# Attention on one core: value sums of four units issued as one block, and scores on half the rows without zero padding

## The edit

Each unit's copy of the transposed weights goes to one of four PT buffers. The sums of four units are issued as one block, after the fourth copy and ahead of the next unit's transposes; the four products of one half of the keys follow each other, each on another group of 32 columns of the array and of 32 partitions of PSUM. The scores of a unit were two matmuls over 128 rows with 512 columns, in which K4 held each key head twice, beside zeros; now they are four matmuls over 64 rows with 256 columns, two on the upper and two on the lower half of the rows, and K4 has no zeros. The second matmul of the token mix takes 32 rows instead of 128 with zeros. The clearing of K4 and th at the start falls away.

```diff
--- before.py
+++ after.py
@@ -49,7 +49,7 @@
     att_ps=TT, cen=TT, sq=TT, gn_var=TT, gn_dev=TT, cenr=TT, aT_ps=1, aT=C, attg=1, wo_ps=TT, x1=1,
     xk=1, xr=1, kk_ps=1, relu=1, kk=1, rr_ps=1, rr=1, fv_ps=TT, x2=TT,
     x2T_ps=1, x2T=1, x2T_high=1, q_ps=1, q_hi=1, q_lo=1,
-    sc_ps=AUNITS, neg=AUNITS, pr=AUNITS, pt_ps=AUNITS, pt=AUNITS, pv=AUNITS,
+    sc_ps=AUNITS, neg=AUNITS, pr=AUNITS, pt_ps=AUNITS, pt=AUNITS, pv=SETS,
     ot=SETS, ot_ps=SETS, ot2=SETS, at=SETS,
     oT_ps=1, oT=1, wo1_ps=1, res_b=1, y1=1, var3=1, rstd3=1, yn=1, y_done=1,
 )
@@ -93,12 +93,12 @@
         kT, vT, rT, wT = (sb(n, [P, C, T]) for n in ("kT", "vT", "rT", "wT"))
         g = sb("g", [P, C, T])
         at = sb("at_t", [P, TT, E])
-        th = sb("th_t", [P, 5, T])
+        th = sb("th_t", [P, 2, T])
         hid = sb("hid_t", [P, T])
         s0 = sb("s0", [P, C, HS])
         prev = sb("prev", [P, C, 2])
         vaug = sb("vaug_t", [P, TT, KVH, 2 * HS])
-        K4 = sb("K4", [P, KVH, 2, T], F32R)
+        K4 = sb("K4", [P, KVH, T], F32R)
         stat = sb("stat", [P, TT, 6])
         mv = sb("mv", [P, TT, 2])
         ve = sb("ve", [P, 2 * H])
@@ -109,7 +109,7 @@
         AB = sb("AB", [P, NAB, DH, T])
         S = sb("S", [P, 2, DH, T])
         Q4 = sb("Q4", [P, H // 2, T], F32R)
-        PT = sb("PT", [P, 2, E])
+        PT = sb("PT", [P, 4, 2, E])
 
         ps = ctx.enter_context(nc.psum_tensor("ps", [P, 8, 512], F32))
         tm = {n: ps[:, 2 * i:2 * i + 2, :] for i, n in enumerate("ABCD")}
@@ -291,7 +291,7 @@
                     for h2 in range(2):
                         for part in range(4):
                             at_ = h2 * 64 + part * 16
-                            sp.dma_start(K4[at_:at_ + 16, :, h2, :].bitcast(F32),
+                            sp.dma_start(K4[at_:at_ + 16, :, :].bitcast(F32),
                                          kscr[part % 2].rearrange("(g k) t -> k g t", k=HS)).then_inc(sem["k4_in"], 16)
                 if a is not None:
                     sp.wait_ge(sem["y_done"], count(a, "y_done", 1))
@@ -335,10 +335,8 @@
                                    pattern=[[HS, nh]], channel_multiplier=-1))
             const(gp.affine_select(out=h3, in_=h3, compare_op=ALU.is_ge, fill=0.0, base=HS - 1,
                                    pattern=[[HS, nh], [0, HS]], channel_multiplier=-1))
-            const(gp.memset(th[:], 0.0))
             const(gp.memset(hid[:], 0.0))
             const(gp.memset(vaug[:], 1.0))
-            const(gp.memset(K4[:].bitcast(F32), 0.0))
             pool.wait_ge(s_cst, n[0])
             pool.sem_inc(s_const, 1)
 
@@ -443,7 +441,7 @@
                     if s == 4:
                         act.wait_ge(sem["m1_ps"], count(b, "m1_ps", 2))
                     p = MAA * (s % 4)
-                    sc.activation(th[p:p + MAA, s, :], ps[p:p + MAA, 2 + s // 4, 0:T], ACT.Tanh).then_inc(sem["th"], 1)
+                    sc.activation(th[p:p + MAA, s // 4, :], ps[p:p + MAA, 2 + s // 4, 0:T], ACT.Tanh).then_inc(sem["th"], 1)
                 act.wait_ge(sem["proj_ps"], count(b, "proj_ps", VS + 1))
                 if a is not None:
                     act.wait_ge(sem["q_lo"], count(a, "q_lo", 1))
@@ -484,12 +482,11 @@
                     ins.then_inc(sem["pr"], 1)
                 if 1 <= i <= AUNITS:
                     act.wait_ge(sem["pt_ps"], count(a, "pt_ps", i))
-                    if past(a, "pv", i - 1):
-                        act.wait_ge(sem["pv"], count(a, "pv", i - 1))
-                    sc.copy(PT[:], tm["D"]).then_inc(sem["pt"], 1)
+                    if past(a, "pv", (i - 1) // 4):
+                        act.wait_ge(sem["pv"], count(a, "pv", (i - 1) // 4))
+                    sc.copy(PT[:, (i - 1) % 4, :, :], tm["D"]).then_inc(sem["pt"], 1)
                 if 0 <= i - 2 < AUNITS and (i - 2) % 4 == 3:
-                    if past(a, "pv", i - 1):
-                        act.wait_ge(sem["pv"], count(a, "pv", i - 1))
+                    act.wait_ge(sem["pv"], count(a, "pv", (i - 2) // 4 + 1))
                     if past(a, "at", (i - 2) // 4):
                         act.wait_ge(sem["at"], count(a, "at", (i - 2) // 4))
                     sc.copy(OT, ps[:, 5, :]).then_inc(sem["ot"], 1)
@@ -706,7 +703,7 @@
                         dve.wait_ge(sem["pt_ps"], count(a, "pt_ps", i - 1))
                     dve.sem_inc(s_seen, 1)
                     for h in range(GRP):
-                        sps = tm["AB"[i % 2]][:, h // 2, (h % 2) * T:(h % 2) * T + T]
+                        sps = tm["AB"[i % 2]][:, h % 2, (h // 2) * T:(h // 2) * T + T]
                         ins = vv.tensor_tensor_reduce(
                             out=SM[:, (i + 1) % 2, h, :], in0=sps, in1=mask[:, i // KVH, :], scale=-1.0,
                             scalar=3.0e38, op0=ALU.add, op1=ALU.min, accum_out=nmax[:, i % 2, h:h + 1])
@@ -866,9 +863,10 @@
                     if j >= 2:
                         pe.wait_ge(sem["x5m"], count(b, "x5m", j - 1))
                     pe.wait_ge(sem["th"], count(b, "th", j + 1))
+                    p = MAA * (s % 4)
                     for c in range(C):
-                        ins = mm(fm["CD"[j % 2]][:, c, :], mw2[:, s // 4, c * P:(c + 1) * P], th[:, s, :],
-                                 start=True, stop=True)
+                        ins = mm(fm["CD"[j % 2]][:, c, :], mw2[p:p + MAA, s // 4, c * P:(c + 1) * P],
+                                 th[p:p + MAA, s // 4, :], start=True, stop=True)
                         if c % 2:
                             ins.then_inc(sem["w2_ps"], 1)
 
@@ -933,8 +931,10 @@
                 if past(a, "neg", i - 1):
                     pe.wait_ge(sem["neg"], count(a, "neg", i - 1))
                 for h in range(2):
-                    ins = mm(tm["AB"[i % 2]][:, h, :], Q4[:, 2 * kv + h, qt * P:(qt + 1) * P],
-                             K4[:, kv, :, :].rearrange("p a t -> p (a t)"), start=True, stop=True)
+                    for h2 in range(2):
+                        rows = slice(64 * h2, 64 * h2 + 64)
+                        ins = mm(tm["AB"[i % 2]][:, h2, h * T:(h + 1) * T], Q4[rows, 2 * kv + h, qt * P:(qt + 1) * P],
+                                 K4[rows, kv, :], start=True, stop=True)
                 ins.then_inc(sem["sc_ps"], 1)
 
             def turns(a, i):
@@ -953,17 +953,16 @@
                         ins = nc.tensor.transpose(ps[:, 5, h * P:(h + 1) * P], OT[:, h * P:(h + 1) * P], ident[:])
                     ins.then_inc(sem["ot_ps"], 1)
 
-            def sums(a, i):
-                if 2 <= i < AUNITS + 2:
-                    kv = (i - 2) % KVH
-                    pe.wait_ge(sem["pt"], count(a, "pt", i - 1))
-                    if kv % 4 == 0:
-                        if past(a, "ot2", (i - 2) // 4):
-                            pe.wait_ge(sem["ot2"], count(a, "ot2", (i - 2) // 4))
-                    at_ = 32 * (kv % 4)
-                    for t in range(2):
-                        ins = mm(ps[at_:at_ + 32, 5, :], vaug[:, t, kv, :], PT[:, t, :], start=(t == 0), stop=(t == 1))
-                    ins.then_inc(sem["pv"], 1)
+            def sums(a, n):
+                gs = n % (KVH // 4)
+                pe.wait_ge(sem["pt"], count(a, "pt", 4 * n + 4))
+                if past(a, "ot2", n):
+                    pe.wait_ge(sem["ot2"], count(a, "ot2", n))
+                for t in range(2):
+                    for j in range(4):
+                        ins = mm(ps[32 * j:32 * j + 32, 5, :], vaug[:, t, 4 * gs + j, :], PT[:, j, t, :],
+                                 start=(t == 0), stop=(t == 1))
+                ins.then_inc(sem["pv"], 1)
 
             def body(b, a):
                 if b is not None:
@@ -979,17 +978,14 @@
                         scores(a, i + 1)
                     if b is not None and i == 1:
                         pe.wait_ge(sem["bonus"], count(b, "bonus", 1))
-                    late = i > 3 and i % 4 == 2
                     if a is not None:
+                        if 5 <= i < AUNITS + 2 and (i - 2) % 4 == 3:
+                            sums(a, (i - 2) // 4)
                         turns(a, i)
-                        if not late:
-                            sums(a, i)
                     if b is not None and i == 1:
                         pe.wait_ge(sem["gate"], count(b, "gate", 1))
                     if b is not None and 1 <= i <= UNITS:
                         reduce(b, i - 1)
-                    if a is not None and late:
-                        sums(a, i)
                     if b is not None and i == UNITS + 1:
                         pe.wait_ge(sem["att"], count(b, "att", C))
                         if a is not None:
```

## What the kernel has to compute

```python
q = q.reshape(b, l, KVH, GROUPS, HD).transpose(0, 2, 3, 1, 4)
k = k.reshape(b, s, KVH, HD).transpose(0, 2, 1, 3)
v = v.reshape(b, s, KVH, HD).transpose(0, 2, 1, 3)
scores = jnp.einsum('bkgld,bksd->bkgls', q, k) * scale
scores = scores + encoder_attention_mask[:, :, None, :, :]
attn = jax.nn.softmax(scores, axis=-1)
out = jnp.einsum('bkgls,bksd->bkgld', attn, v)
```

```python
xxx = jnp.tanh((xn + sx * maa_x) @ maa_w1).reshape(b, l, 5, 1, EXTRA_MAA)
xxx = jnp.matmul(xxx, maa_w2).reshape(b, l, 5, E)
```

## The kernel as it stood

| what | value |
|---|---|
| time, median of 3 runs | 1903.07 us (1903.07 to 1903.6) |
| profiled execution: its own time is the span from its first to its last instruction | 1901.6 us |
| TensorE clock granted over it, mean share of 2.4 GHz | 0.943 |
| busy: TensorE matmul (PE) | 1575.9 us, 83% |
| busy: VectorE (DVE) | 1240.9 us, 65% |
| busy: GpSimd (POOL) | 687.6 us, 36% |
| busy: ScalarE (ACT) | 593.9 us, 31% |

### Its profile

One profiled execution on the slowest core, in us unless ns is written; L12 is line 12 of the kernel. 1 busy time (PEld: TensorE's weight loads), 2 busy tenths in 40 slices (PEclk: granted clock), 3 DMA queues, 4 the chain that ended last, 5 costly groups with the idle time before them and its releaser, 6 DMA issues.

```text
span 1901.6 us, 19677 instructions
## 1 busy us (share of the span) xinstructions
PE 1575.9 (83%) x6272; PEld 1026.1 (54%) x6272; DVE 1240.9 (65%) x2648; ACT 593.9 (31%) x1118; POOL 687.6 (36%) x386
## 2 busy tenths in 40 slices
PE   7656889888888889888898888888988888988385
PEld 5534675446655575445754566445755457544232
DVE  2896359853897448963598538974499635985131
ACT  1001224421344124432244223441244322442162
POOL 3561135421453234512354214532355123542001
PEclk9867999999999999999999999999999999999698
DMA  8233242125321262223422253212622234212400
GB/s 317 70 85 56 47 92 78 56 50 87 75 78 39 46 125 65 71 39 69 94 78 56 50 90 74 78 36 49 118 70 73 39 70 93 78 56 39 72 1 11
DMA packets 68928, 136.52 MB, mean 72 GB/s; under 512 B 6865, under 2 KB 46033, under 8 KB 67537
## 3 DMA queue, kind: packets, MB, share of 16 engines
q1 hardware_dynamic: 68816, 135.09, 31.4%
HBM read 116.20 MB, written 18.87 MB: 71 GB/s over the span
## 4 chain that ended last, share of the span: by engine, by line
PE 36%; issue 29%; POOL 16%; DVE 12%; ACT 5%; POOLq 0%; DMA 0%; DVEq 0%; ACTq 0%; SPq 0%
PE ps L819 13%; POOL AB L372 9%; PE ps L826 7%; DVE S L663 5%; PE ps L965 5%; POOL S L380 3%; PE ps L928 3%; PE ps L947 2%; PE ps L870 2%; ACT PT L489 1%; PE ps L834 1%; DVE S L659 1%; POOL xab L363 1%; DVE xab L710 1%; POOL at_t L397 1%
## 5 line engine op out<-in xcount | busy, mean ns | idle before, releaser
L663 DVE TENSOR_TENSOR_SCAN S<-wT,s,AB 128x255 f32<-128x255 f32 x512 | 382.6, 805 | 18.5 <-POOL AB L372 18.5
L380 POOL TENSOR_TENSOR S<-S,rT 128x512 f32<-128x512 f32 (+1 forms) x128 | 199.8, 1561 | 412.2 <-DVE S L663 412.2
L928 PE MATMUL ps<-S,pick 128*128 128x256 f32 x1024 | 267.9, 408 | 75.3 <-POOL S L380 75.3
L482 ACT ACTIVATE xab<-xab,nmax 128x256 f32<-128x256 f32 x512 | 218.2, 497 | 298.4 <-DVE nmax L710 298.4
L372 POOL TENSOR_TENSOR AB<-AB,kT 128x1024 f32<-128x1024 f32 x128 | 304.7, 2383 | 0.0
L928 PEld LDWEIGHTS ps<-S,pick 128*128 128x128 f32 x1024 | 197.4, 200 | 164.3 <-issue 98.1
L965 PE MATMUL ps<-PT,vaug_t 128*32 128x512 f32 x512 | 246.7, 605 | 3.5 <-ACT sx_t L478 2.3
L710 DVE CUSTOM_DVE_ANT_0 xab<-ps,sx_t 128x256 f32<-128x256 f32 x512 | 185.1, 414 | 59.6 <-PE ps L947 36.0
L659 DVE COPY S<-s 128x4 f32<-128x4 f32 x128 | 176.5, 1379 | 10.4 <-PE ps L928 8.7
L625 DVE SCALAR_TENSOR_TENSOR xab<-ps,vec,sx_t 128x256 f32<-128x256 f32 x160 | 68.4, 479 | 173.8 <-PE ps L870 173.8
L363 POOL TENSOR_TENSOR xab<-xab,xnT_t 128x1024 f32<-128x1024 f32 (+1 forms) x40 | 82.2, 2055 | 263.7 <-DVE xab L625 240.4
(11 more groups left out here) (134 smaller groups left out, 2213.6 us busy)
## 6 DMA issues: line engine op xcount, KB each, us to landing
AB<-v_scratch SPq DMA_DIRECT2D x128, 512.0 KB
Q<-q_scratch SPq DMA_DIRECT2D x64, 256.0 KB, 10.5
K<-k_scratch SPq DMA_DIRECT2D x64, 128.0 KB, 5.2
x_in_t<-in_x SPq DMA_DIRECT2D x8, 512.0 KB, 3.6
v_scratch<-vT SPq DMA_DIRECT2D x8, 512.0 KB, 8.2
rT<-in_ctxT SPq DMA_DIRECT2D x8, 512.0 KB, 3.3
q_scratch<-kT SPq DMA_DIRECT2D x8, 512.0 KB, 3.0
q_scratch<-rT SPq DMA_DIRECT2D x8, 512.0 KB, 3.2
```

Source lines behind the costliest of these rows:

```text
L380: gp.tensor_tensor(state, state, rT[:, c:c + 1, :].to_broadcast([P, dl, T]), ALU.mult).then_inc(sem["y_low"], 1)
L482: ins = sc.activation(SM[:, (i + 1) % 2, h, :], SM[:, (i + 1) % 2, h, :], ACT.Exp, scale=-1.0, bias=nmax[:, i % 2, h:h + 1])
L663: ins = vv.tensor_tensor_scan(S[:, u % 2, k, 1:T], wT[:, c, 0:T - 1], AB[:, u % NAB, k, 0:T - 1], begin[:, k:k + 1], ALU.mult, ALU.add)
L928: ins = mm(out, pick[:, HS - 1 - dd:HS - 1 - dd + P], S[:, u % 2, k, :], start=False, stop=(dd == HS - 1))
```

## Measured

Slower: a run takes 1.2% more time than it did.

The changed kernel takes 1929.35 us (median of 4 runs, 1927.85 to 1932.03) against 1903.34 us: slower by a ratio of 1.0119 (95% interval 1.0098 to 1.0141). The profiled execution has a span of 1926.7 us, and the granted TensorE clock fell from 0.943 to 0.882. The prediction was 1888 us and faster.

The account below looks back on a forecast made before the run. GpSimd and VectorE bound the steps, TensorE the stages' ends, and copy, transposes and sums the last stretch. Savings of 11 us there, 3 us at stage ends and 1 us at the start sum to 15 us: 1888 us, range 1874 to 1897.

Parts of the forecast that it names:

- the half-row scores: Attention score matmuls over 64 rows: claimed to be off the path or unchanged, so no gain or loss counted.
- the spread: Second matmul of the token mix, now over 32 rows: claimed off the path or unchanged, nothing counted.
- The last stretch: Last sequence's attention running alone: a 4.1 us unit falls to some 2.9 us; some 11 us saved.
- the sums leaving the loop: Last stretch: four copies of P take the sums out of the copy, transposes, sums chain; some 11 us.
- the block: Sums of four units, sixteen passes ahead of a unit's transposes: put at 2.5 us, one step in four about 5.4 us.
- the turned outputs: Last stretch: the step of the turned outputs grows to about 4.5 us.
- The stages' ends: Last product with r to last sum, where TensorE closes: grouped sums end sooner, 3 us over seven stages.
- the steps: Recurrence beside attention: GpSimd and VectorE alternate, 6.7 us a step; TensorE off that path, so cheaper sums gain nothing.
- The start: Start of the program: shorter clearing saves 1 us.
- column groups that do not overlap: Slower case: bursts hold TensorE 7.4 us, tail +3 us a group, stage ends +5 us, about 1940 us; slower chance 0.07.

Follow-up runs that it names:

- the sums and scores alone: The changed kernel with 32 empty TensorE instructions ahead of its first period and the token mix's second matmul over 128 rows again: 1894.65 us, ratio 0.9951 to before.

## Review

### Why the prediction was wrong

**The main cause: the place of the loop's code, 24.6 us.** The prediction added up the work that the change takes away from TensorE and put the half-row scores and the spread at nothing ("off the path or unchanged"). This is the step that failed, for the scores as for the spread. The scores, cut into twice as many matmuls, put 64 more instructions (2718 instead of 2654) into TensorE's program ahead of its loop, and that moved the loop. The changed kernel took 1929.35 us; the same kernel with 32 empty TensorE instructions ahead of its first period took 1904.74 us. Nothing was computed differently, only the loop body lay 32 places further on. The reverse holds too: the kernel before, moved by 64 empty instructions, went from 1905.1 to 1934.2 us.

The trace shows the mechanism at the return to the top of the loop. TensorE's sequencer runs ahead, and takes the branch some 3.9 us before the last matmul of the pass ends. Before, the first transposes start 3.7 to 3.8 us after the branch, just in time to hide it. In the changed kernel they start 6.5 to 7.1 us after it: the first instruction of the loop comes after 3.4 to 3.8 us, one packet of the instruction queue (16384 bytes) having set out 0.9 to 1.0 us after the branch, and the transposes only after a second packet, which sets out 4.0 to 4.9 us after it. The kernel before sends the same two packets at the same times, but its transposes do not wait for the second. In the version moved by 32 places the loop's first instruction is there after 0.3 us, no packet sets out before 7.2 us, and the transposes start after 3.77 us, when the pass before is done. This fits a top of the loop that in the slow versions lies across a border of what is fetched at once, so that two fetches stand one behind the other. That the place decides is shown; the border is inferred. One more run bears on it: with 192 empty instructions the changed kernel's loop lies 64 + 192 = 256 places behind that of the kernel before, and the return looks as it does there (two packets, transposes 3.8 to 3.9 us after the branch, no stop), as it would with a border every 256 places. The Trainium skill, "Runtime: NRT & Kernel Launch", section "Instruction fetch mechanics", says that code is fetched in blocks and that a taken branch out of the window at hand must wait for its block; the trace agrees, with the 3.4 to 3.8 us.

Of the 24.6 us the stop itself is 14.6 us, five times 2.9 us. The rest comes behind it. After the stop the clock granted was 1.2 GHz for part of the next stretch, from the token mix to the value projection: for 28.4 us over seven periods, against 6.8 us in the version moved by 32 places and 10.2 us in the kernel before, which had such drops in three periods without any stop. In a middle period the first matmuls of the token mix took 3.78 us instead of the 2.60 us that they take in the version moved by 32 places. From the first statistics to the value projection the changed kernel needs 159.9 us over seven periods, that version 135.8 us: 24.1 us.

**The spread, put at nothing: 10.1 us.** With the 32 empty instructions in place, giving the second matmul of the token mix its 128 rows back took the time from 1904.74 to 1894.65 us. With the loop body where the change had put it the same edit was worth 15.9 us (1929.35 to 1913.43 us), with 192 empty instructions 5.9 us (1924.36 to 1918.47 us); so the sign is the same in all three, and the size hangs on the place. The 32-row matmuls were done sooner, 2.96 instead of 3.72 us for sixteen records, but what follows waits for GpSimd either way, and TensorE stood idle for 1.75 instead of 0.99 us. Then the clock dropped: 20.4 us at 1.2 GHz in this stretch over all periods, none with 128 rows, and the stretch took 29.2 instead of 26.7 us. In the two periods in which no drop fell into it, it still took 27.5 us. These 0.8 us fit the passages between 32-row and 128-row matmuls: from start to start, a later 32-row group took 1.92 instead of 1.73 us and the key projection after it 7.11 instead of 6.90 us. Whether the clock answers to the 32 rows or to the longer idle time was not separated; the two came and went together.

**The last stretch: right mechanism, mis-sized.** The forecast was 11 us from the sums leaving the loop; from the first scores to the last sum it was 75.7 - 71.7 = 4.0 us. The packing itself did better than assumed: four passes at a time start within 20 ns of each other, and a block takes 1.92 us at 2.4 GHz where 2.5 us had been put. But the granted clock of this stretch fell from 0.95 to 0.64, which the forecast had left as it was: a block took 3.64 us, and the eight transposes of a unit that the lower clock caught took 1.95 us instead of 1.06 us. Four units with their block take 1863.95 - 1846.93 = 17.0 us, where 15.7 us were forecast (one step of 5.4 us with the block, one of 4.5 us with the turned outputs, two of 2.9 us) and 17.8 us were taken before. After the last copy the sums of four units now stand instead of one, 3.7 us instead of 2.0 us. Whether the packed sums or the half-row scores let the clock fall was not tried. The projection after the attention took 7.15 us instead of 9.20 us; that is most of the other 2.7 us of the last stretch, and it was not forecast.

**The stages' ends and the steps: right.** 3 us were counted for the ends of seven stages; it was 43.3 - 39.9 = 3.4 us, and 2.6 us with the sums and scores alone. The steps were said to gain nothing, since GpSimd and VectorE set their pace: a step took the same 6.7 us, though the granted clock of TensorE fell there too, and all steps together took between 802.9 and 809.7 us in every version, 806.9 us before.

**The start: right for TensorE, not for the time.** The first transposes came at 7.6 instead of 9.8 us without the clearing, but the first period as a whole was 1.5 us longer at its query projection (213.8 instead of 212.3 us).

Together: the sums and scores gained 10.4 us, of 14 us forecast without the start; the spread gave 10.1 us back and the place of the loop 24.6 us, which makes 1905.1 - 10.4 + 10.1 + 24.6 = 1929.4 us. The shares of the last two hang on the order: with the spread taken back first it is 15.9 us, and 18.8 us are left for the place (1913.43 to 1894.65 us). That the 10.4 us come near the forecast is in part luck. In the trace of that run 6.9 us are gained in the last stretch and 2.6 us at the stages' ends, as the mechanism says; but 4.9 us come from the token mix, where the drops of the clock in three periods of before are gone, and 4.6 us are lost again in the steps and in the second half of the first layer. The way to a slower end that the prediction had named, column groups that do not overlap, did not happen.

### What to carry to other kernels

A change that adds or removes instructions ahead of a loop moves the loop's code, and that alone was worth 24.6 us here: before a small loss or gain is believed, look at the idle time put down to "issue" at the first instruction of a pass, and move the body by a few dozen empty instructions, placed where the engine waits anyway. Work taken from an engine that also waits for others is not a gain by its own size: here the 32-row matmuls ended 0.8 us sooner, TensorE only waited longer, and the lower matmul clock behind it was paid by the next stretch that TensorE bounds (29.2 instead of 26.7 us). So price a change in the stretches behind it too, and take each of its parts back singly, since one part (here the 32-row matmuls) may undo another's gain.

### What the runs showed of the hardware

- Packing over columns was close to perfect for float32: sixteen passes of 512 columns, on four groups of 32 columns of the array, took 1.92 us at 2.4 GHz, against 16 x 0.46 = 7.4 us in a row. The Trainium skill, "TensorE: Matmul & The Clock Gate", section "Part 3: Packing small matmuls — row/col tiling", gives 2.38 times for three column tiles; measured here was 3.9 times for four.
- At a return to the top of a loop, the first instruction reached TensorE's sequencer 0.3 us after the branch in one place of the code and 3.4 to 3.8 us after it in others, and the first matmul up to 7.1 us after it; 32 places decided.
- An empty semaphore instruction on TensorE is not free: 192 of them follow each other every 0.15 us, from 0.9 to 30.1 us, and the first transposes wait until 30.3 us; 32 of them are done at 5.7 us, and the transposes, which wait for their data until 7.8 us, do not feel them.
- Where TensorE did not set the pace, a lower clock cost no time: from the fourth to the last product of the recurrence, over seven periods, the changed kernel was granted 1.2 GHz for 126 us instead of 10 us, and the stretch took 577.5 instead of 579.0 us (TensorE also had less to do in it).
